# Attention ahead of a mixture of experts: resident rows, another order of the first scores, filler products

**Profiler page.** How to read it: one execution, slowest core, us unless ns; L and a number is a source line. 1 busy time by engine, 2 the same in 40 slices (tenths; PEclk the granted TensorE clock), 3 DMA queues, 4 the chain that set the end, 5 groups by cost and what they waited for, 6 DMA issues and landing times.

```text
span 1235.0 us, 14613 instructions
## 1 busy us (share of the span) xinstructions
PE 1224.1 (99%) x5440; PEld 1014.3 (82%) x5440; DVE 673.0 (54%) x1217; ACT 270.7 (22%) x507; POOL 5.8 (0%) x17
## 2 busy tenths in 40 slices
PE   8999999999999999999999999999999999999998
PEld 6888888888888888888888888888888888888886
DVE  4754475456544565456444655465446645564443
ACT  4611131113211231113111311132112211231111
POOL 1000000000000000000000000000000000000000
PEclk9999999999999999999999999999999999999999
DMA  7320002000200020001100020002000200000001
GB/s 219 123 102 1 1 1 102 0 0 0 102 0 0 0 102 0 0 0 49 53 0 0 0 102 0 0 0 102 0 0 0 102 0 0 0 0 1 18 18 35
DMA packets 25298, 38.00 MB, mean 31 GB/s; under 512 B 1266, under 2 KB 20978, under 8 KB 25282
## 3 DMA queue, kind: packets, MB, share of 16 engines
q1 hardware_dynamic: 24928, 36.97, 8.6%
q0 software_dynamic: 352, 0.82, 0.3%
q10 hardware_dynamic: 2, 0.00, 0.0%
HBM read 35.69 MB, written 2.10 MB: 31 GB/s over the span
## 4 chain that ended last, share of the span: by engine, by line
PE 98%; DVE 1%; ACT 0%; DMA 0%; SPq 0%; issue 0%; DVEq 0%
PE bank L276 63%; PE bank L286 32%; PE bank L246 1%; PE bank L266 1%; DMA bias<-in_L_cond_braak_embed 0%; PE bank L321 0%; PE bank L254 0%; PE bank L236 0%; PE bank L230 0%; SPq L161 0%; DVE h L492 0%; DVE acc L480 0%; ACT L386 0%; DVE acc L507 0%; ACT x1hi L382 0%
## 5 line engine op out<-in xcount | busy, mean ns | idle before, releaser
L276 PE MATMUL bank<-x1lo,up_hi 128*128 128x512 f32 x1152 | 448.8, 390 | 0.9 <-DVE h L492 0.9
L276 PE MATMUL bank<-x1hi,up_lo 128*128 128x512 f32 x1152 | 448.2, 389 | 0.0
L276 PE MATMUL bank<-x1hi,up_hi 128*128 128x512 f32 x1152 | 448.2, 389 | 0.0
L492 DVE TENSOR_TENSOR h<-bank,silu 128x512 f32<-128x512 f32 x288 | 199.1, 691 | 339.1 <-PE bank L276 337.8
L386 ACT ACTIVATE silu<-bank 128x512 f32<-128x512 f32 x288 | 172.2, 598 | 786.9 <-PE bank L276 786.9
L276 PEld LDWEIGHTS bank<-x1lo,up_hi 128*128 128x128 f32 x1152 | 216.3, 188 | 46.2 <-issue 0.9
L276 PEld LDWEIGHTS bank<-x1hi,up_lo 128*128 128x128 f32 x1152 | 216.3, 188 | 45.0
L276 PEld LDWEIGHTS bank<-x1hi,up_hi 128*128 128x128 f32 x1152 | 216.3, 188 | 44.7
L286 PE MATMUL bank<-h_lo,down_hi 128*128 128x512 f32 x576 | 224.2, 389 | 0.0
L286 PE MATMUL bank<-h_hi,down_lo 128*128 128x512 f32 x576 | 224.1, 389 | 0.0
L286 PE MATMUL bank<-h_hi,down_hi 128*128 128x512 f32 x576 | 224.1, 389 | 0.0
(11 more groups left out here) (41 smaller groups left out, 152.2 us busy)
## 6 DMA issues: line engine op xcount, KB each, us to landing
up_in<-in_L_cond_Wg SPq DMA_DIRECT2D x7, 1024.0 KB, 4.8
up_in<-in_L_cond_Wu SPq DMA_DIRECT2D x7, 1024.0 KB, 6.9
down_in<-in_L_cond_Wd SPq DMA_DIRECT2D x7, 1024.0 KB, 9.4
xn<-in_x SPq DMA_DIRECT2D x8, 256.0 KB, 4.5
kn<-in_fside_BxSxS SPq DMA_DIRECT2D x8, 256.0 KB, 4.7
vn<-in_fside_BxSxS SPq DMA_DIRECT2D x8, 256.0 KB, 4.0
out<-y SPq DMA_DIRECT2D x8, 256.0 KB, 2.2
up_in<-in_L_cond_Wg SPq DMA_DIRECT2D x4, 256.0 KB, 3.0
```

Source lines behind the costliest of these rows:

```text
L276: last = pe.matmul(ps[j % 2][:, :], w[:, at + d, f * P:(f + 1) * P], a[:, d, n * BLK:(n + 1) * BLK], start=(d == 0 and k == 0), stop=(d == ...
L492: dve.tensor_tensor(h[j % 2][:, :], u_ps[j % 2][:, :], silu[j % 2][:, :], ALU.mult).then_inc(h_done, 1)
```

**Timings so far.**

| what | before |
|---|---|
| median of 3 runs | 1236.14 us (1235.64 to 1236.27) |
| the profiled execution's own time | 1236.91 us |
| its span in the profile | 1235.0 us |
| TensorE products busy | 1224.1 us, 99% |
| VectorE busy | 673.0 us, 54% |
| ScalarE busy | 270.7 us, 22% |
| granted TensorE clock, first 10 us | 1.00 |
| TensorE busy, first 10 us | 4.29 us |
| key rows loaded as keys and again as values | 8 loads each, 256 KB |

**Reference program.**

```python
bias = braak_embed[braak_stages][..., None]
attn = softmax(einsum('bsd,btd->bst', query + bias, key))
x = x + einsum('bst,btd->bsd', attn, key)          # key is the value too
...
g, u = einsum('bsd,edf->ebsf', x, Wg), einsum('bsd,edf->ebsf', x, Wu)
expert = einsum('ebsf,efd->ebsd', silu(g) * u, Wd)
shared = (silu(x @ Sg) * (x @ Su)) @ Sd
x = x + (1 - sg) * einsum('be,ebsd->bsd', gates, expert) + sg * shared
```

**Change tried.** All rows of x and key get a buffer of their own and are issued without waits; the values are read from the key's buffers, the results are stored from x's buffers, and transposed keys lie in four buffers shared with the feed-forward stage. The first two biases are issued behind the rows of batch 0 only. TensorE begins with five products of the identity, and eight products of a zeroed tile precede the scores of batch 0, which come before the transposes of batches 1 and 2; these run two batches ahead from then on. Loops over the batches are unrolled, and each engine's program is reordered to match.

```diff
-        xn = [sb(f"xn{i}", [P, ST, D]) for i in range(2)]
-        kn = [sb(f"kn{i}", [P, ST, D]) for i in range(2)]
-        vn = [sb(f"vn{i}", [P, ST, D]) for i in range(2)]
+        xn = [sb(f"xn{i}", [P, ST, D]) for i in range(B)]
+        kn = [sb(f"kn{i}", [P, ST, D]) for i in range(B)]
...
+        y = xn
+        kT = [t[:, :].rearrange("p (d s) -> p d s", d=DT) for t in (*silu, *h)]
...
-            load_rows(xn[0][:, :, :], x, 0, x_loaded[0])
-            load_rows(kn[0][:, :, :], key, 0, k_loaded[0])
-            load_rows(xn[1][:, :, :], x, 1, x_loaded[1])
-            load_rows(kn[1][:, :, :], key, 1, k_loaded[1])
-            sp.wait_ge(stage_loaded, 16)
-            for b in range(2):
-                load_bias(sp, b).then_inc(first_bias_loaded[b], 16)
-            for b in range(2):
-                load_rows(vn[b][:, :, :], key, b, v_loaded[b])
...
+            for b in range(B):
+                load_rows(xn[b][:, :, :], x, b, x_loaded[b])
+                load_rows(kn[b][:, :, :], key, b, k_loaded[b])
+                if b == 0:
+                    sp.wait_ge(stage_loaded, 16)
+                    for i in range(2):
+                        load_bias(sp, i).then_inc(first_bias_loaded[i], 16)
+                if b >= B - 3:
+                    load_first_weights(b - (B - 3))
+            load_first_weights(3)
...
+            def warm(n):
+                for _ in range(n):
+                    pe.matmul(attn_ps[:, 0:P], ident[:, :], ident[:, :], start=True, stop=True)
+            def warm_rounded(n, width):
+                for _ in range(n):
+                    pe.matmul(attn_ps[:, 0:width], h_hi[0][:, 0:P], h_hi[0][:, 0:width], start=True, stop=True)
...
-            transpose_xk(0, 0)
-            transpose_xk(1, 1)
-            scores(0, 0)
-            with pe.Fori(1, B - 2, 2) as b:
-                for i in range(2):
-                    slot = (1 + i) % 2
-                    scores(b + i, slot)
-                    transpose_probs(b + (i - 1), 1 - slot)
-                    transpose_xk(b + (i + 1), 1 - slot)
-                    attend(b + (i - 1), 1 - slot)
-            scores(B - 1, 1)
-            transpose_probs(B - 2, 0)
+            warm(5)
+            transpose_xk(0)
+            pe.wait_ge(warm_ready, 1)
+            warm_rounded(4, 2 * P)
+            warm_rounded(4, P)
+            scores(0)
+            transpose_xk(1)
+            transpose_xk(2)
+            for b in range(1, B - 2):
+                scores(b)
+                transpose_probs(b - 1)
+                transpose_xk(b + 2)
+                attend(b - 1)
+            scores(B - 2)
+            transpose_probs(B - 3)
+            scores(B - 1)
+            attend(B - 3)
+            transpose_probs(B - 2)
...
+            copy_xk(0)
+            copy_xk(1)
+            exponentials(0)
+            copy_xk(2)
+            for b in range(1, B - 1):
                 copy_probsT(b - 1)
+                if b + 2 < B:
+                    copy_xk(b + 2)
+                exponentials(b)
+                if b >= 3:
+                    act.wait_ge(first_w_loaded[(b - 3) // 2], W_LOADS)
+                    weights_high(b - 3)
+                if b >= 2:
+                    x1_high(b - 2)
             copy_probsT(B - 2)
...
+            dve.memset(h_hi[0][:, 0:2 * P].bitcast(F32), 0.0).then_inc(warm_ready, 1)
+            queries(0)
+            maxima(0)
+            queries(1)
+            normalise(0)
+            for b in range(1, B - 1):
+                maxima(b)
+                queries(b + 1)
+                normalise(b)
+                residual(b - 1)
+                if b >= 3:
+                    weights_low(0, b - 3)
+                if b >= 2:
+                    x1_low(b - 2)
+            maxima(B - 1)
+            normalise(B - 1)
+            x1_low(B - 3)
             residual(B - 2)
             x1_low(B - 2)
```

**Estimate beforehand.** The prediction took TensorE to bound the kernel from the first scores on, so only attention's two ends could move the time: 1236.1 - 3.3 (start) + 2.5 (end) = 1235.3 us, range 1232.6 to 1237.1 us.

**Effect.** New time over old: 1.0022, so close to no change.

The changed kernel took 1239.70 us (median of 18 runs, 1237.31 to 1241.28) against 1236.61 us before (18 runs, 1235.64 to 1237.34): slower by a ratio of 1.0022, 95% interval 1.0016 to 1.0029. The profiled execution had a time of 1238.76 us and a span of 1236.8 us, 1.8 us above the span of before. The spread grew from 1.7 to 4.0 us.

| mean granted clock of the execution | runs | mean time |
|---|---|---|
| 1.000 | 4 | 1237.88 us |
| 0.999 | 4 | 1238.63 us |
| 0.998 | 7 | 1239.80 us |
| 0.997 | 3 | 1241.08 us |

The account below looks back on a forecast made before the run.

Parts of the forecast that it names:

- That the start is 3.3 us faster: Start of attention: earlier scores of batch 0 and sooner full pace, less 0.88 us for moved transposes, gain 1.5 to 4.5 us.
- TensorE bounds the kernel from the first scores on: Whole kernel: the chain of waits lies on TensorE almost without a break, so only attention's two ends can move the time.
- That scores of batch 0 start at 7.1 us: Start of attention: bias behind two row loads lands near 6.3 us, so these scores start 2.5 us earlier than 9.62 us.
- That TensorE reaches full pace near 10 us: Start of attention: filler products keep TensorE occupied until the bias is there, giving full pace near 10 us, not 16.
- That the end of attention loses 2.5 us: Last round: scores of batch 7 wait about 2.0 us, a later stall adds about 0.5 us; bounds 1 to 3 us.
- the stall before the third up product: After attention: later residual and softmax lengthen this stall, 0.55 us before, by about 0.5 us.
- The way to a slower time that was named: Start: six late biases on GpSimd's queue drop TensorE to slow pace at batch 2, about 1239.2 us; chance of slower 0.07.

**Why the prediction was wrong.**

The forecast was 1235.3 us, a start that gains 3.3 us and an end that loses 2.5 us, with 1232.6 to 1237.1 us as range; the kernel took 1239.70 us, 3.1 us more than before. (By the bounds given for the two ends, 1.5 and 3 us, the upper end of the range would have been 1237.6 us; the measured time lies above that too.)

The main cause of the measured outcome is that the transposes of x and key run two batches ahead. With them put back to one batch ahead alone, and everything else of the change kept, the kernel took 1236.18 us, against 1239.70 us changed and 1236.62 us before. This order costs twice: a fixed 1.9 us at the end of attention, and at the start a loss that differs between executions, since it asks for rows a batch earlier and, in every execution profiled with it and with the early biases, TensorE stood waiting for them.

- *That the start is 3.3 us faster* is the step that failed. The prediction held that TensorE bounds the kernel from the first scores on, and its sum went from these scores straight to the later ones, with nothing for a wait between them. It never asked when the rows of batches 1 and 2 land. Their loads stand behind the two biases and are issued from 4.58 us, not from 1.89 us, so TensorE waited 2.3 us in all for them in the profiled execution. The clock then fell to 0.50, and the scores of batch 1 took 3.44 us instead of about 1.9 us. At the transposition of probabilities of batch 5, on equal work, that execution stood at 40.42 us, level with 40.41 us before: nothing was gained. By the medians, with 1.9 us of the loss at the end, the start lost 1.2 us, and in the repeated runs of the changed kernel 1.9 us.
- *That scores of batch 0 start at 7.1 us*, the first term of that gain, was right: 7.02 us. *That TensorE reaches full pace near 10 us* was too careful: those scores already took 1.94 us, not the 3.4 us of half pace. That the filler products brought this about is likely but not shown, since no run leaves them out alone.
- *That the end of attention loses 2.5 us* was right in mechanism and large in size. The scores of batch 7 waited 1.67 us for their queries (2.0 us forecast), with VectorE's maxima at 42.23 us, 0.93 us after the transposition ahead of them, and the stall before the third up product grew by 0.1 us (0.5 us forecast). From that transposition to the fourth up step, on equal work, the loss is 1.91 us, and in five profiled executions with this end, of four kernels, the stretch took 21.17 to 21.19 us. With transposes one batch ahead it took 19.20 us, against 19.28 us before. With the attend step of batch 5 put ahead of the scores of batch 7 it took 20.10 us in the one execution profiled, though that kernel's median, 1240.26 us, did not fall.
- *The way to a slower time that was named*, biases of GpSimd's queue that come late for the queries of batch 2, at 1239.2 us, came near the time by luck, not by its cause. In the changed kernel no wait on them is on the path. It showed up only where the rows no longer held the start: with transposes one batch ahead, scores of batch 2 waited 1.41 us for biases that landed at 17.8 us. By this trace that is why that kernel gains only 0.4 us on before, within its interval; no run brought these biases earlier.

What the fallen clock costs in the median is not settled. In two profiled executions of the changed kernel the scores of batch 1 took 3.44 us with the clock at 0.50 and 1.89 us at 1.00, but a longer wait comes with the fall, and both go into the times: 1237.88 us on average at a mean clock of 1.000, 1241.08 us at 0.997. The clock alone is not the cause: an execution at 1.00 up to the end of attention still took 1238.03 us, and the 1.9 us at the end are lost at 1.00. Products put into the three waits for rows gave 1238.94 us and kept the mean clock at 0.999 or 1.000, but in the execution profiled it fell to 0.50 all the same. Why the same row load, issued at 6.05 to 6.08 us, was in use at 12.97 us in one execution and at 15.23 us in another was not found.

**What to carry to other kernels.**

When a step is made to start earlier, list what each following step needs and when that lands, in the same order as the engine's program. TensorE, which took its steps in program order here, stood 2.3 us at rows that were not there, and work taken ahead (two batches instead of one) also pulled its loads' deadlines ahead. Work taken out of the last round of a pipeline was cover for another engine's chain; look at that engine's backlog in the last round, not at its share of the span. Filler products do not bring the operand: where the key rows came 1.93 us after the last filler, the clock still fell to 0.50.

**What the hardware showed that was not expected.**

- With two small loads in front, about half as much was moved. With the two biases (128 KB each) issued before the rows of batch 1, the DMA engines moved 117 to 130 GB/s in the stretch from 4 to 6 us, in six profiled executions, at a busy share of 0.84 in one and 0.59 to 0.65 in the others; in the kernel before, with rows ahead of the biases, they moved 246 GB/s in that stretch at a share of 0.86, and with the changed kernel's biases put behind the rows of batch 1, 239 GB/s at 0.87. The two biases also kept the issuing engine from 2.08 to 4.54 us, so fewer loads were under way; how much of the difference is due to that was not measured.
- The same loads land at different times: the transposes of the key rows of batch 2, which waited for them, began at 12.97, 13.23, 15.13 and 15.23 us in four profiled executions with the same order of loads. In the two late ones the DMA engines moved 155 and 144 GB/s from 12 to 14 us, in the two early ones 186 and 237 GB/s, at a busy share of 0.90 to 0.93 in all four.
- The granted clock reads 1.00 at the start even where the pace is half. Before, sixteen score products from 9.62 us took 6.70 us, and eight later ones 1.73 us, while the record says 1.00 for every stretch from 10 to 16 us. The Trainium skill (TensorE: Matmul & The Clock Gate, "Seeing it yourself") warns that the recorded events of the clock have been observed to be unreliable on this chip; this case agrees for the start of a run, so there the pace is to be read from the products. Later in the run record and pace agree: 0.50 in the changed kernel from 14 to 16 us, where eight scores took 3.44 us.
